# Second layer of a two-layer cross-attention: a group's value matmuls in one burst, and the first two heads' query scores one after the other

## The chip, the cores and the metric

The kernel runs on one core of one Trainium2 chip. The metric is the device time of one execution in microseconds (us).

## The reference, cut to what matters

Two layers of cross-attention are applied one after the other to 8 batches of 256 queries of width 160, with 20 heads of 8 dimensions. Each batch has a context of 512 tokens of width 256: 77 text tokens and 435 image tokens. Per layer and head, the text tokens and the image tokens are attended to separately, each with a softmax of its own, and the two results are added:

```python
q = split_heads(hidden @ Wq.T, H)
k, v = split_heads(text @ Wk.T, H), split_heads(text @ Wv.T, H)
out_text = merge_heads(softmax(q k^T * sm_scale) v)
k_ip, v_ip = split_heads(ip @ Wk_ip.T, H), split_heads(ip @ Wv_ip.T, H)
out_ip = merge_heads(softmax(q k_ip^T * sm_scale) v_ip)
out = (out_text + out_ip) @ Wo.T + bo + hidden
```

The first layer has an additional "semantic" term in its image scores and a mask on its image result. The second layer, which the change touches, is the code above.

## The kernel before, in words

After a preparation (keys and values of all batches), the kernel works through 16 items: the 8 batches of layer 0, then the 8 batches of layer 1 (the "second layer"). An item has 5 groups of 4 heads (HG = 4). Each engine has a program of its own, written out by hand; the engines meet at semaphores only, and each takes its instructions strictly in its own order. Within a group every program goes through 16 steps (`at` = 0 to 15), and constants at the head of the file say at which step a piece of work is issued; the second entry of each constant is for the second layer. A step is a place in the order of an engine, not a time.

The pieces of a group g in the second layer, engine by engine:

- **TensorE.** `by_query` (L699) makes the scores of a head of the group two ahead (g+2) with queries as rows: two matmuls of 96x512 for one head, into one of two PSUM banks (`by_query_bank[j % 2]`, j the head). They serve only to find each query's largest score. It waits until the head before the last one has been read out of that bank (`a_taken`). `by_key` (L728) makes the scores of group g itself with keys as rows, eight halves of two matmuls each, alternately into two banks; a half waits for the exponentials of the half two before it. `turn_max` (L769) transposes the split maxima of group g+1 and waits for GpSimd's last split instruction (`m_split`). `times_values` (L746) multiplies the exponentials of group g-1 by the values: 4 chunks of keys x 4 heads, fp32, 32 instructions, each head on 32 columns of the array. `turn_values` (L756) transposes that sum after ScalarE has copied it. Once per item, in its group 1, `turn_o` (L783) and `project_out` (L792) make the output projection of the item before.
- **VectorE.** `maxima` (L1065 for the text keys, L1076 for the image keys) takes the maxima of the four heads of g+2 at steps 3, 7, 10 and 14, one head after the other; the second instruction of a head raises `a_taken`. `weigh` (L1083, L1086) divides the turned sums of group g-1 at step 13, so between the third and the fourth head.
- **ScalarE.** `exponentials` (L933) at the even steps 0 to 14, `take_m_rows` (L946) at step 6, `copy_pv` (L951), which copies the sum of `times_values`.
- **GpSimd.** `split_max` (L501 to L508) splits the maxima of group g+1 into three bf16 parts in four instructions; it waits for all four heads of g+1 (`a_taken`), that is for the fourth head that VectorE took in the group before. `join` (L517, L520) follows `weigh`.
- **SyncE** sends the turned maxima back as extra rows of the queries (L376) and loads keys and queries.

The order of TensorE's program, which the change rearranges:

```python
for at in range(STEPS):
    for i in range(HALVES):
        if BY_KEY_AT[layer][i] == at:
            by_key(n, layer, g, i, slot)
    if at == TURN[layer] and not (final and g == NG - 1):
        turn_max(...)
    if at == PE_TURN_VALUES[layer] and before:
        turn_values(*before)
    for a in range(HALVES):
        if ahead and BESIDE[layer][a] == at:
            by_query(*ahead, a)
    if at == PE_TURN_O[layer] and g == 1 and y_here(n):
        turn_o(n - 1, layer_before)
    if before and at in PE_PV[layer]:
        times_values(*before, *(c for c in range(KC) if PE_PV[layer][c] == at))
```

The second-layer entries that stay as they are: `BY_KEY_AT` (0, 0, 4, 4, 8, 8, 12, 12), `TURN` 6, `PE_TURN_VALUES` 12, `DVE_MAX` (3, 7, 10, 14), `DVE_WEIGH` 13.

Of the kernel before, what the change touches and what calls it, by code (L numbers as in the profile page):

```python
# [45 lines left out]
STEPS = 2 * HALVES  # L46
TURN = (6, 6)
BY_KEY_AT = ((0, 2, 4, 6, 8, 10, 12, 14), (0, 0, 4, 4, 8, 8, 12, 12))
BESIDE = ((0, 3, 3, 4, 8, 9, 12, 14), (1, 1, 5, 5, 9, 9, 13, 13))
PE_TURN_O, PE_TURN_VALUES, PE_Q1 = ((9, 9), (15, 12), 15)  # L50
PE_PV = ((5, 5, 11, 11), (2, 2, 10, 10))
PE_OUT = (15, 14)
EXP_AT = ((8, 2, 4, 12, 15, 10, 12, 14), (0, 2, 4, 6, 8, 10, 12, 14))
ACT_TAKE, ACT_COPY, ACT_HI = ((6, 6), (11, 10), 15)
DVE_WEIGH, DVE_FINISH, DVE_REST = ((15, 13), 1, 15)
DVE_MAX = ((2, 4, 7, 8, 9, 9, 14, 15), (3, 7, 10, 14))
POOL_JOIN, POOL_SPLIT, POOL_PLACE, POOL_Q1 = ((0, 0), (0, 0), (0, 3), (0, 0))
# [21 lines left out]
def build(nc, x, xT, ctxT, mask, wk_text, wk_ip, wv_text, wv_ip, wq, wo, bo,  # L79
# [10 lines left out]
    with ExitStack() as ctx:  # L90
# [189 lines left out]
        def q1_here(n, layer):  # L280

            return (layer == 0 and not (isinstance(n, int) and n == 0)) or (isinstance(n, int) and n == B)
# [305 lines left out]
        def _(pe):  # L588
# [102 lines left out]
            def by_query(n, g, i):  # L691

                if i == 0:
                    pe.wait_ge(kq_in[g].sem, kq_in[g].at(n, 2))
                j, t = divmod(i, QT)
                if t == 0:

                    pe.wait_ge(a_taken.sem, a_taken.at(n, HG * g + j - 1))
                mm = pe.matmul(by_query_bank[j % 2][:, t, :], qs[0:MROW, g, j, t * P:(t + 1) * P],  # L699
                               ks[0:MROW, g, j, :], start=True, stop=True)  # L700
                if t == QT - 1:
                    mm.then_inc(a_ready.sem, 1)
# [34 lines left out]
            def times_values(n, g, *chunks):  # L737

                if 0 in chunks:
                    pe.wait_ge(probs_ready.sem, probs_ready.at(n, HALVES * (g + 1)))  # L740

                    pe.wait_ge(weighed_ready.sem, weighed_ready.at(n, g))
                    pe.wait_ge(v_placed.sem, v_placed.at(n, g + 1))
                for c in chunks:
                    for j in range(HG):
                        mm = pe.matmul(pv_bank[VW * j:VW * (j + 1), 0:S], vtile[:, g, c, j, :],  # L746
                                       probs[:, (HG * g + j) % RING, c * S:(c + 1) * S],
                                       start=(c == 0), stop=(c == KC - 1))
                if KC - 1 in chunks:
                    mm.then_inc(pv_ready.sem, 1)  # L750
# [21 lines left out]
            def turn_o(n, layer):  # L772

                pe.wait_ge(joined.sem, joined.at(n, 2 * NG))

                if n < ITEMS - 1:
                    pe.wait_ge(m_row_out.sem, m_row_out.at(n + 1, 3))
                pe.wait_ge(y_ready.sem, y_ready.at(n - 1, 1))
                if layer == 0:
                    pe.wait_ge(q1_rest.sem, q1_rest.at(n - 1, 1))  # L780
                for m in range(2):
                    for t in range(QT):
                        mm = pe.transpose(misc[:, m * S + t * P:m * S + (t + 1) * P],  # L783
                                          o_wide[:, t * C + m * P:t * C + (m + 1) * P], id_f[:, :])
                mm.then_inc(o_turned.sem, 1)
# [39 lines left out]
            def item(n, layer, slot):  # L825
# [3 lines left out]
                for g in range(NG):  # L829
                    ahead = (n, g + 2) if g + 2 < NG else (None if final else (n + 1, g + 2 - NG))  # L830
                    before = (n, g - 1) if g > 0 else (None if edge and n == 0 else (n - 1, NG - 1))
                    for at in range(STEPS):
# [10 lines left out]
# [7 lines that stand above are left out]
                        if at == PE_YT and g == 2 and q1_here(n, layer):  # L850
# [363 lines left out]
```

## Time and profile before

| what | us |
|---|---|
| median of 3 runs (815.15 to 815.32) | 815.16 |
| the profiled execution | 813.98 |
| its span in the profile | 812.2 |
| TensorE matmul busy / VectorE / ScalarE / GpSimd | 765.4 / 612.8 / 534.8 / 357.4 |

Busy times are of the whole span; the second layer takes about its last 287 us. A matmul row's end is modelled and matmuls overlap, so the start-to-start distances of TensorE's rows say more than their lengths. "Idle before" in square brackets is the time in which an engine had nothing to do, with what ended it.

### The profile page before, as it was taken

How to read it: one execution, taken by the hardware profiler on the slowest of the kernel's cores; microseconds unless marked ns; L12 is line 12 of the kernel's file. 1: busy time of each engine (PE TensorE's matmuls, PEld its weight loads, DVE VectorE, ACT ScalarE, POOL GpSimd, SP SyncE). 2: the span in 40 equal slices, each digit the busy share in tenths (PEclk: the TensorE clock that was granted, in tenths of full speed). 3: DMA queues.
4: the chain of work that ended last, by engine and by line, in shares of the span. 5: the costliest groups of instructions: out<-in, count | busy, mean ns of one | idle time of the engine just before them, and what ended most of it. 6: DMA issues, size and time to landing. Idle time of an engine off the chain costs nothing.

```text
span 812.2 us, 18625 instructions
## 1 busy us (share of the span) xinstructions
PE 765.4 (94%) x5872; PEld 418.0 (51%) x5872; DVE 612.8 (75%) x1569; ACT 534.8 (66%) x1139; POOL 357.4 (44%) x829
## 2 busy tenths in 40 slices
PE   5999999859999999999999999899999999999996
PEld 4667667514455455545454545454544545455453
DVE  5444454469989888989989898878788887878871
ACT  2444434318788788787877788767676677766764
POOL 1222222226676676776767675723233232322321
PEclk9999999969999999999999999999999999999999
DMA  8999999973243525344435341324232232332311
GB/s 233 345 316 308 307 297 334 320 255 105 78 129 93 153 67 163 86 124 122 112 107 143 102 123 53 102 74 127 68 93 77 69 91 71 91 90 75 90 30 29
DMA packets 94348, 114.80 MB, mean 141 GB/s; under 512 B 8349, under 2 KB 73885, under 8 KB 94237
## 3 DMA queue, kind: packets, MB, share of 16 engines
q1 hardware_dynamic: 94260, 113.72, 46.6%
q8 instruction: 44, 0.72, 0.4%
q14 instruction: 44, 0.35, 0.1%
HBM read 59.80 MB, written 49.96 MB: 135 GB/s over the span
## 4 chain that ended last, share of the span: by engine, by line
PE 44%; issue 24%; POOL 11%; DVE 9%; ACT 6%; SPq 3%; DMA 1%; POOLq 0%; DVEq 0%; ACTq 0%
PE pv_bank L746 15%; PE by_key L728 12%; PE by_query L699 8%; ACT probs L933 5%; DVE fused L1073 4%; POOL probs L474 3%; POOL probs L530 2%; PE by_key L733 2%; PE pv_bank L756 2%; SPq L343 1%; DVE mx L1065 1%; PE misc L792 1%; DVE probs L1102 1%; PE misc L783 1%; DVE weighed L1086 1%
## 5 line engine op out<-in xcount | busy, mean ns | idle before, releaser
L933 ACT ACTIVATE probs<-by_key 128x512 f32<-128x512 f32 x400 | 219.1, 588 | 57.9 <-PE by_key L728 49.0
L728 PE MATMUL by_key<-qs,ks 120*128 120x256 bf16 x1280 | 230.7, 276 | 16.4 <-DMA qs<-mrow 5.8
L699 PE MATMUL by_query<-ks,qs 96*128 96x512 bf16 x640 | 211.6, 386 | 7.6 <-DVE mx L1073 6.9
L933 ACT ACTIVATE probs<-probs 128x512 f32<-128x512 f32 x240 | 142.0, 623 | 53.4 <-DVE probs L1102 43.3
L728 PEld LDWEIGHTS by_key<-qs,ks 120*128 120x128 bf16 x1280 | 95.2, 98 | 153.8 <-issue 73.9
L746 PE MATMUL pv_bank<-probs,vtile 128*32 128x256 f32 x2560 | 171.1, 385 | 0.8 <-ACT probs L933 0.8
L1076 DVE TENSOR_REDUCE mx<-by_query 128x2 f32<-128x870 f32 x160 | 169.0, 1056 | 0.0
L517 POOL TENSOR_TENSOR weighed<-weighed,mask_sb 128x64 f32<-128x64 f32 x80 | 23.4, 292 | 246.1 <-DVE weighed L1086 246.1
L1065 DVE TENSOR_REDUCE mx<-by_query 128x2 f32<-128x154 f32 x320 | 100.7, 315 | 25.9 <-PE by_query L699 21.7
L746 PEld LDWEIGHTS pv_bank<-probs,vtile 128*32 128x32 f32 x2560 | 67.1, 109 | 85.9 <-issue 32.7
L1073 DVE CUSTOM_DVE_ANT_0 fused<-by_query,ctx_sb 128x435 bf16<-128x435 f32 x160 | 92.0, 605 | 0.0
L474 POOL TENSOR_TENSOR probs<-probs 128x512 bf16<-128x512 f32 x32 | 37.0, 1155 | 123.9 <-DVE probs L1029 123.9
L1073 DVE CUSTOM_DVE_ANT_0 fused<-by_query,sem_q 128x435 bf16<-128x435 f32 x144 | 82.8, 605 | 0.0
L699 PEld LDWEIGHTS by_query<-ks,qs 96*128 96x128 bf16 x640 | 60.1, 98 | 37.3 <-DVE mx L1073 16.6
L530 POOL TENSOR_TENSOR probs<-probs,sem_k 128x512 f32<-128x512 f32 x60 | 75.6, 1273 | 6.0 <-ACT probs L940 5.9
L530 POOL TENSOR_TENSOR probs<-probs,wv_sb 128x512 f32<-128x512 f32 x60 | 75.7, 1276 | 0.0
L940 ACT ACTIVATE probs<-by_key 128x512 f32<-128x512 f32 x120 | 69.5, 579 | 8.5 <-PE by_key L728 8.4
L1025 DVE TENSOR_TENSOR probs<-by_query,probs 128x512 f32<-128x512 f32 x32 | 22.1, 691 | 66.0 <-ACT probs L878 55.9
L951 ACT ACTIVATE sums<-pv_bank 128x256 f32<-128x256 f32 x80 | 30.7, 384 | 42.2 <-PE pv_bank L746 42.1
L733 PE MATMUL by_key<-sem_k,id_r 128*128 128x512 f32 x160 | 57.5, 440 | 0.0
L1102 DVE TENSOR_TENSOR probs<-by_key,wv_sb 128x512 f32<-128x512 f32 x60 | 39.5, 687 | 15.9 <-PE by_key L728 15.7
L1083 DVE RECIPROCAL inv<-pv_bank 128x16 f32<-128x16 f32 x80 | 20.4, 255 | 41.0 <-PE pv_bank L756 41.0
(117 smaller groups left out, 942.7 us busy)
## 6 DMA issues: line engine op xcount, KB each, us to landing
ks<-k_stack SPq DMA_DIRECT2D x80, 288.0 KB
k_stack<-probs SPq DMA_DIRECT2D x48, 384.0 KB, 4.7
qs<-q_stack SPq DMA_DIRECT2D x80, 144.0 KB
sem_k_dram<-probs SPq DMA_DIRECT2D x16, 512.0 KB, 4.6
sem_k<-sem_k_dram SPq DMA_DIRECT2D x12, 512.0 KB, 4.9
k_stack<-probs SPq DMA_DIRECT2D x48, 96.0 KB, 3.5
q_stack<-probs SPq DMA_DIRECT2D x24, 192.0 KB, 2.2
q_stack<-q_parts SPq DMA_DIRECT2D x24, 192.0 KB, 3.2
```

The lines of the kernel that those rows point to most:

```text
L474: pool.tensor_tensor(parts[u][:, 2, :], rest[u], parts[u][:, 1, :], ALU.subtract).then_inc(split_done.sem, 1)
L530: pool.tensor_tensor(probs[:, (HG * g + j) % RING, keys], probs[:, (HG * g + j) % RING, keys], sem_k32[slot][:, keys], ALU.add).then_inc(s ...
L699: mm = pe.matmul(by_query_bank[j % 2][:, t, :], qs[0:MROW, g, j, t * P:(t + 1) * P], ks[0:MROW, g, j, :], start=True, stop=True)
L728: mm = pe.matmul(o[:, c * S:(c + 1) * S], ks[0:KROWS, g, j, k * P:(k + 1) * P], qs[0:KROWS, g, j, :], start=(not here or c == 0), stop=not ...
L733: mm = pe.matmul(o[:, :], id_r[:, :], sem_k[slot][:, p, :], start=False, stop=(p == 1), skip_group_check=True)
L746: mm = pe.matmul(pv_bank[VW * j:VW * (j + 1), 0:S], vtile[:, g, c, j, :], probs[:, (HG * g + j) % RING, c * S:(c + 1) * S], start=(c == 0) ...
L933: act.activation(place, src, ACT.Exp, scale=SCALE).then_inc(probs_ready.sem, 1)
L940: act.activation(probs[:, (HG * g + j) % RING, part * 512:(part + 1) * 512], by_key_bank[i % 2][:, :], ACT.Copy).then_inc(s_copied.sem, 1)
L1065: dve.tensor_reduce(mx[:, g, :, 0, j], scores[:, :, 0:T], AX, ALU.max)
L1073: last = dve.tensor_tensor_reduce(discard[:, f0:f0 + L - T], scores[:, t, T:L], sem_q[slot][:, t, :], 1.0, -3.0e38, ALU.add, ALU.max, mx[: ...
L1076: last = dve.tensor_reduce(mx[:, g, :, 1, j], scores[:, :, T:L], AX, ALU.max)
L1102: dve.tensor_tensor(probs[:, (HG * g + j) % RING, keys], by_key_bank[i % 2][:, :], sem_k32[slot][:, keys], ALU.add).then_inc(s_added.sem, 1)
```

## The change

Three constants, each in its second-layer entry only:

```diff
-BESIDE = ((0, 3, 3, 4, 8, 9, 12, 14), (1, 1, 5, 5, 9, 9, 13, 13))
+BESIDE = ((0, 3, 3, 4, 8, 9, 12, 14), (1, 1, 1, 1, 9, 9, 13, 13))
-PE_PV = ((5, 5, 11, 11), (2, 2, 10, 10))
+PE_PV = ((5, 5, 11, 11), (7, 7, 7, 7))
-ACT_TAKE, ACT_COPY, ACT_HI = ((6, 6), (11, 10), 15)
+ACT_TAKE, ACT_COPY, ACT_HI = ((6, 6), (11, 7), 15)
```

TensorE's order within a group of the second layer goes from

by_key 0, 1; by_query head 0; values, chunks 0 and 1; by_key 2, 3; by_query head 1; turn_max; by_key 4, 5; by_query head 2; values, chunks 2 and 3; by_key 6, 7; turn_values; by_query head 3

to

by_key 0, 1; by_query heads 0 and 1; by_key 2, 3; turn_max; values, chunks 0 to 3; by_key 4, 5; by_query head 2; by_key 6, 7; turn_values; by_query head 3.

ScalarE's copy of the sum moves from behind the sixth exponential to between take_m_rows and the fifth. No instruction is added or removed, and VectorE's, GpSimd's and SyncE's programs stay as they are.

## Rows read from the trace of the kernel before

**Rows 1.** The page: TensorE's busy share and granted clock in 40 slices, in tenths.
```profile
PE   5999999859999999999999999899999999999996
...
PEclk9999999969999999999999999999999999999999
```

**Rows 2.** The chain that ended last, in order of time: start, length, what.
```profile
640.58 0.44 PE misc L783 x4
...
643.39 1.09 PE misc L792 x8
...
648.25 0.43 PE by_query L699 x2
648.68 1.00 PE pv_bank L746 x16
...
653.87 0.60 ACT probs L933
...
654.51 0.39 PE by_key L728 x2
```

**Rows 3.** Timeline of VectorE, 651 to 658.2 us: start, length, instruction, idle before.
```profile
651.23 0.31 DVE L1065 TENSOR_REDUCE mx<-by_query 128x2 f32<-128x154 f32 x1
651.46 1.05 DVE L1076 TENSOR_REDUCE mx<-by_query 128x2 f32<-128x870 f32 x1
652.43 0.31 DVE L1065 TENSOR_REDUCE mx<-by_query 128x2 f32<-128x154 f32 x1
...
654.02 0.32 DVE L1065 TENSOR_REDUCE mx<-by_query 128x2 f32<-128x154 f32 x1 [0.32 <-PE by_query L699]
...
655.38 0.32 DVE L1065 TENSOR_REDUCE mx<-by_query 128x2 f32<-128x154 f32 x1
...
657.32 0.26 DVE L1083 RECIPROCAL inv<-pv_bank 128x16 f32<-128x16 f32 x1 [0.65 <-PE pv_bank L756]
...
658.11 1.06 DVE L1076 TENSOR_REDUCE mx<-by_query 128x2 f32<-128x870 f32 x1
```

**Rows 4.** Timeline of GpSimd, the same stretch.
```profile
652.71 0.20 POOL L501 CAST mpart<-mx 128x16 bf16<-128x16 f32 x1 [0.62 <-DVE mx L1076]
...
653.65 0.22 POOL L508 TENSOR_TENSOR mpart<-mres,mpart 128x16 bf16<-128x16 f32 x1
```

**Rows 5.** Timeline of TensorE's matmuls, the same stretch.
```profile
652.94 0.61 PE L728 MATMUL by_key<-qs,ks 120*128 120x256 bf16 x4
653.39 0.60 PE L699 MATMUL by_query<-ks,qs 96*128 96x512 bf16 x2
653.92 0.29 PE L769 MATMUL misc<-id_b,mpart 128*128 128x128 bf16 x2
654.04 0.86 PE L728 MATMUL by_key<-qs,ks 120*128 120x256 bf16 x4
654.74 0.60 PE L699 MATMUL by_query<-ks,qs 96*128 96x512 bf16 x2
655.27 1.07 PE L746 MATMUL pv_bank<-probs,vtile 128*32 128x256 f32 x16
...
656.84 0.44 PE L756 MATMUL pv_bank<-id_f,sums 128*128 128x128 f32 x2
```

**Rows 6.** Timeline of ScalarE, the same stretch.
```profile
653.37 1.09 ACT L933 ACTIVATE probs<-by_key 128x512 f32<-128x512 f32 x2 [0.97 <-PE by_key L728]
...
656.41 0.38 ACT L951 ACTIVATE sums<-pv_bank 128x256 f32<-128x256 f32 x1 [0.74 <-PE pv_bank L746]
656.70 1.09 ACT L933 ACTIVATE probs<-by_key 128x512 f32<-128x512 f32 x2
```

**Rows 7.** Timeline of VectorE, early and late in the second layer: two fourth heads.
```profile
530.41 1.06 DVE L1076 TENSOR_REDUCE mx<-by_query 128x2 f32<-128x870 f32 x1
...
790.48 1.06 DVE L1076 TENSOR_REDUCE mx<-by_query 128x2 f32<-128x870 f32 x1
```

**Rows 8.** Timeline of TensorE at the kernel's end: the last group's values, all in one burst.
```profile
802.20 1.93 PE L746 MATMUL pv_bank<-probs,vtile 128*32 128x256 f32 x32 [0.79 <-ACT probs L933]
```

## The prediction, made before the changed kernel was run

> **What bounds the kernel now.** I read the page first. TensorE is busy for eight or nine tenths of nearly every slice [rows 1], so at first sight anything that packs TensorE's stream tighter should pay. The chain of waits, in order of time, is the second view. In the second layer it repeats with every group: TensorE's own work, broken once by ScalarE (a 0.60 us exponential, then a by_key half that had waited for it) [rows 2]. From one fourth head to the next VectorE row of the same kind, 651.46 to 658.11 us, the period is 6.65 us [rows 3]. The third view is the timeline of each engine through one such group, and it shows a second loop that lies close behind. VectorE has only two short idle times in the period, 0.32 us before the second head and 0.65 us before the reciprocal [rows 3]; and TensorE's turn_max stands behind GpSimd's split, which stands behind VectorE's fourth head [rows 3 to 5].
>
> I count from D, the end of the fourth head of the group ahead: 651.46 + 1.05 = 652.51 us [rows 3]. GpSimd starts its split at D + 0.20 and ends it at 653.65 + 0.22 = D + 1.36 [rows 4]. turn_max starts at D + 1.41, by_key 4 and 5 at D + 1.53, by_query of the third head at D + 2.23 [rows 5]. VectorE starts that head at D + 2.87, and the reciprocal, held up by turn_values, at D + 4.81; the next D is 658.11 + 1.06 = 659.17 us, D + 6.66 [rows 3]. What the reader is to see: whatever TensorE puts between turn_max and by_query of the third head lies on this loop, and only the 0.65 us of idle time before the reciprocal can take it up.
>
> **The change, part by part.**
>
> *The values' second half leaves its place behind by_query of the third head.* Two halves as now cost 1.00 us each on the chain [rows 2]. The one burst of 32 in the trace lasts 1.93 us, a half of 16 lasts 1.07 [rows 5, 8]: the second 16 add only 0.86, so the burst takes about 1.00 + 0.86 = 1.86 us to the next matmul. The step into a half costs 0.10 more: a by_query pair counts 0.43 us on the chain [rows 2], and from such a pair's start to the values' it is 0.53 (654.74 to 655.27) [rows 5]. So on TensorE's own account a group saves about 0.14 + 0.10 = 0.24 us. The Trainium skill has the same in a rule (TensorEngine Tiling, Key Properties): changing the tiling mode, as between the values' 32-column tiles and the full array, drains the engine, so one burst instead of two pays half the changes. By that rule alone the kernel becomes faster; the rows agree that such a change costs something, and it stands below as a rival.
>
> *The whole burst now stands between turn_max and by_key 4 and 5, so ahead of by_query of the third head.* The first half used to run in the time in which TensorE would have waited for GpSimd's split; now it comes after that wait. From D: turn_max at 1.41 as now (the split is started by the same D, and nothing TensorE does earlier can hasten it); values at 1.41 + 0.12 + 0.10 = 1.63, where 0.12 is 653.92 to 654.04 [rows 5]; by_key 4 and 5 at 1.63 + 1.86 = 3.49; by_query of the third head 0.45 later (652.94 to 653.39) [rows 5], at 3.94; VectorE on it 0.64 later (654.74 to 655.38) [rows 3, 5], at 4.58, instead of 2.87. A head takes VectorE 1.20 us before the next instruction can start (651.23 to 652.43) [rows 3], so the reciprocal could start at 5.78.
>
> *turn_values comes with by_key 6 and 7 only, and these now hang on exponentials that can't start before the burst is over.* by_key 4 starts at 3.49, its exponential 0.43 later (652.94 to 653.37) [rows 5, 6], at 3.92; the copy of the sum, moved ahead of it, starts within 0.14 us of the burst's end and holds ScalarE for 0.29 (656.41 to 656.70) [rows 6], which ends at the same 3.92, so I cost that move at nothing (without that cover, up to 0.1). Two exponentials take 1.09 [rows 6]: 5.01. by_key 7 follows 0.05 later (653.37 + 1.09 = 654.46 to 654.51) [rows 2, 6], and turn_values 0.3 to 0.45 after that (one half's two matmuls and the step to fp32; not shown without a wait before, so between 0.2 and 0.55). The reciprocal starts 0.48 after turn_values (656.84 to 657.32) [rows 3, 5]: at 5.9. This is a little later than 5.78, and it decides. From the reciprocal to the next D it is 1.85 us (657.32 to 659.17) [rows 3]. The next D is at **7.75**, against 6.65: **1.10 us more in each group**.
>
> *The second head's scores move from step 5 to step 1.* They need the bank that the fourth head leaves at D. In the new order TensorE is ready for them at about D + 7.1 (turn_values at 5.42, some 0.4 for it, 0.43 for by_query, 0.45 for by_key 0 and 1, 0.43 for the first head), so it waits some 0.6 us for the next D, with by_key 2 and 3, turn_max and the burst queued behind. This wait costs nothing: from D the scores take 0.05 + 0.43, by_key 2 and 3 take 0.45, together 0.93, and turn_max can't start before 1.41. So this edit is hidden behind GpSimd's split by 0.48 us, and I give it 0; if that cover were gone, each 0.1 us by which the pair came later would cost 0.1.
>
> *What is absorbed.* TensorE then idles about 0.6 us ahead of the pair and 0.48 ahead of turn_max. Where turn_o (0.44) and project_out (1.09) stood on the chain [rows 2], once per item, they now fall into by_key 6's wait and into these idle times: 0.44 fits between 3.94 + 0.43 and 5.06, and 1.09 into 0.6 + 0.48, just. So group 1 of an item costs 7.75 as the others do.
>
> *The sum.* From D of the first item's group 0 (530.41 + 1.06 = 531.47) to D of the last item's group 2 (791.54) there are 37 groups in 260.07 us, 7.03 in the mean because of the projections [rows 7]. At 7.75 they take 286.75: +26.7 us. The first group starts from the first layer's D and comes out within 0.1 us of now. The last two groups have no group ahead; there the burst delays by_key 4 to 7 and so the last exponentials: the last burst starts 802.20 - 791.54 = 10.66 us after the last D now [rows 7, 8], and by the same steps at about 12.25: +1.6. In all **+28.3 us**. Against the profiled execution's own 813.98 us (span 812.2) that is 842.3; its median stands 1.2 us higher, at 815.16, and gives 843.5. I say **843**. The bounds: with the reciprocal at 5.78 and no cost of stepping into the burst a group takes 7.53, which gives 835; with the burst at twice 1.00 and turn_values 0.1 later it takes 7.99, which gives 853.
>
> **The rivals.**
>
> *A, faster: TensorE's stream is the bound, as its full slices say.* For it: the chain is TensorE nearly throughout [rows 2]. Against it: VectorE's idle time of 0.97 us per period can't take up a third head that is 1.71 us later. Without that loop, by_key 3 would wait for two exponentials (1.5 us from by_key 0), then come 0.22 for its matmuls, 0.22 for turn_max, 1.86, the 0.43 + 1.09 + 0.05 to by_key 7, and from there some 1.2 to the next by_key 0: 6.6 us, the period of now. Only the projections of an item, 1.5 us on the chain now, would half fall into waits: some 0.4 us in each of 8 items, 812 us; with all of 0.24 x 40 groups on top of the median, 805.6. It decides only if VectorE could start the third head by D + 3.6, 1.20 before the reciprocal of now. Chance 0.05.
>
> *B, no change: a wait takes the place of the one removed.* The ScalarE wait at by_key 5 goes, the one at by_key 7 comes, and the period stays 6.65: 815 us. It needs the same slack as A. Chance 0.03.
>
> *C, slower but less: the bank is what decides, not the split.* If turn_max could start right behind by_key 3 at D + 0.94, the loop would be 7.75 - 0.48 = 7.27, 0.24 over the mean of now: 37 x 0.24 + 1.6 = 10.5 us more, 826. Against it: turn_max waited for GpSimd in the group read, starting 0.05 after the split's end [rows 4, 5]. Chance 0.03.
>
> *D, much slower: the idle times lower TensorE's clock.* At 1.2 instead of 2.4 GHz the stretch from turn_max to VectorE's third head, 3.2 us, doubles: some 118 us more, 960. Against it: in the first slice TensorE is busy for only five tenths, and the granted clock stays at nine tenths or more, the level of 2.4 GHz [rows 1]. Chance 0.02.
>
> **How the numbers follow.** The forecast has 0.87, and its bounds 835 to 853 hold some nine tenths of it; that is the range, with A to D left out. About 0.2%, 1.6 us, is what a measurement of this kernel can tell from no change. Faster 0.05 (A), same 0.03 (B), slower 0.92 (forecast, C, D).
>
> **What would show it.** In the changed trace a second-layer group should take 7.75 us from fourth head to fourth head, group 1 as the others. VectorE should idle about 2 us before the third head, released by by_query, and little before the reciprocal. TensorE should wait about 0.6 us for VectorE at by_query of the second head and about 0.5 us for GpSimd at turn_max. The burst should last 1.93 us. I am wrong if the period is set by a wait elsewhere: if turn_max no longer waits for GpSimd (C), or if VectorE reaches the third head with no idle time (A, B).

## The result, and the profile after

The changed kernel takes 842.87 us (median of 4 runs, 841.46 to 843.82), against 815.17 before: a ratio of 1.0338, 95% interval 1.0323 to 1.0353. The forecast was 843, slower. That its sum is so close is luck in part: three of its terms erred, in opposite directions; they are taken apart below. The profiled execution took 843.48 us, with a span of 841.7. Ratios here and below count only executions at the usual granted clock, which leaves out two of e5's four.

The chain of waits of the changed kernel, in order of time, over one group of the second layer; its columns are those of [rows 2]:

```profile
662.34 0.98 DVE mx L1076
...
663.51 0.21 POOL mpart L501
...
664.45 0.23 POOL mpart L508
...
664.73 0.28 PE misc L769 x2
665.02 1.86 PE pv_bank L746 x32
666.88 0.54 PE by_key L728 x4
667.42 0.45 PE by_query L699 x2
667.89 0.32 DVE mx L1065
...
669.45 0.29 DVE weighed L1086
```

ScalarE has gone from it. The chain now runs round the loop of the prediction: fourth head, GpSimd's split, turn_max, the burst, by_key 4 and 5, the third head's scores, the third head, weigh, and the next fourth head.

VectorE's timeline over the next group, to be held against [rows 3]:

```profile
669.88 1.06 DVE L1076 TENSOR_REDUCE mx<-by_query 128x2 f32<-128x870 f32 x1
...
675.52 0.32 DVE L1065 TENSOR_REDUCE mx<-by_query 128x2 f32<-128x154 f32 x1 [2.19 <-PE by_query L699]
...
676.73 0.25 DVE L1083 RECIPROCAL inv<-pv_bank 128x16 f32<-128x16 f32 x1
...
677.51 1.05 DVE L1076 TENSOR_REDUCE mx<-by_query 128x2 f32<-128x870 f32 x1
```

TensorE's matmuls in the same group, against [rows 5]:

```profile
671.00 0.60 PE L699 MATMUL by_query<-ks,qs 96*128 96x512 bf16 x2 [0.70 <-DVE mx L1076]
...
672.36 0.28 PE L769 MATMUL misc<-id_b,mpart 128*128 128x128 bf16 x2 [0.32 <-POOL mpart L508]
672.57 1.93 PE L746 MATMUL pv_bank<-probs,vtile 128*32 128x256 f32 x32
674.44 0.61 PE L728 MATMUL by_key<-qs,ks 120*128 120x256 bf16 x4
674.89 0.60 PE L699 MATMUL by_query<-ks,qs 96*128 96x512 bf16 x2
...
676.24 0.39 PE L756 MATMUL pv_bank<-id_f,sums 128*128 128x128 f32 x2
```

And its weight loads, of which one matters, the second half of by_key 6 and 7, which waited for the sixth exponential:

```profile
676.00 0.11 PEld L728 LDWEIGHTS by_key<-qs,ks 120*128 120x128 bf16 x2 [0.37 <-ACT probs L933]
```

With D = 669.88 + 1.06 = 670.94 the steps are, forecast in brackets: turn_max D + 1.42 (1.41), burst 1.63 (1.63), by_key 4 3.50 (3.49), by_query of the third head 3.95 (3.94), VectorE on it 4.58 (4.58), the reciprocal 5.79 (5.78 by the third head, 5.9 by turn_values), the next D 7.62 (7.75). The period is 677.51 - 669.88 = 7.63 us, where it was 6.65. VectorE's only idle time in it is the 2.19 us before the third head. TensorE waits 0.70 us for VectorE at the second head's scores and 0.32 us for GpSimd at turn_max (0.6 and 0.5 were expected).

The end of the kernel differs in a way that the order alone does not give. The table of stretches for the changed kernel has, in each line, the stretch and its length, the busy time of TensorE, of its weight loads, of VectorE, ScalarE and GpSimd, then TensorE's granted clock (1.00 is 2.4 GHz) and two columns of DMA:

```profile
816.00:820.00 4.00, 2.77 (x29) 1.32 (x32) 0.27 (x1) 1.56 (x4) 0.84 (x4) 0.76 0.04 12
...
825.00:832.00 7.00, 5.54 (x78) 2.96 (x76) 0.55 (x2) 3.71 (x8) 1.49 (x4) 1.00 0.01 2
...
835.00:841.60 6.60, 3.08 (x12) 2.29 (x10) 0.49 (x1) 0.64 (x2) 0.00 (x0) 0.51 0.08 25
```

And the last stretch of the kernel before:

```profile
806.00:812.00 6.00, 2.01 (x12) 1.53 (x12) 0.49 (x1) 0.64 (x2) 0.44 (x2) 1.00 0.09 27
```

The last projection of the kernel before stands in that stretch:

```profile
807.96 1.35 PE L792 MATMUL misc<-wo_sb,oT 128*128 128x160 f32 x8 [0.73 <-ACT oT L957]
```

TensorE's matmuls at the changed kernel's end, to be held against [rows 8]:

```profile
817.69 0.28 PE L769 MATMUL misc<-id_b,mpart 128*128 128x128 bf16 x2 [1.14 <-POOL mpart L508]
817.91 3.55 PE L746 MATMUL pv_bank<-probs,vtile 128*32 128x256 f32 x32
...
830.38 1.93 PE L746 MATMUL pv_bank<-probs,vtile 128*32 128x256 f32 x32 [0.79 <-ACT probs L933]
...
836.31 2.50 PE L792 MATMUL misc<-wo_sb,oT 128*128 128x160 f32 x8 [0.73 <-ACT oT L957]
```

One burst there takes 3.55 us instead of 1.93, and the last projection 2.50 us instead of 1.35. The granted clock of the projection's stretch is 0.51, the level of 1.2 GHz, where it was 1.00 before.

**Where the 29.5 us between the two spans went.** The first and the last fourth head of the 37 groups that [rows 7] bound are, in VectorE's timeline of the changed kernel:

```profile
531.91 1.05 DVE L1076 TENSOR_REDUCE mx<-by_query 128x2 f32<-128x870 f32 x1
...
815.22 1.06 DVE L1076 TENSOR_REDUCE mx<-by_query 128x2 f32<-128x870 f32 x1
```

- The 37 groups take 816.28 - 532.96 = 283.32 us, 7.66 each in the mean, instead of 260.07: +23.3.
- What comes ahead takes 532.96 instead of 531.47: +1.5.
- What comes behind takes 841.7 - 816.28 = 25.42 instead of 812.2 - 791.54 = 20.66: +4.8. Of this, 830.38 - 816.28 = 14.10 us up to the last burst instead of 10.66 hold the slow burst's 1.62 and 1.8 for the order; the remaining 1.3 follow the last burst, at the lower clock.

The medians lie 27.7 us apart, so some 1.8 of the 29.5 belong to these two executions and not to the change.

### The profile page after: what moved, and what is told of

Its sections match the earlier page's. It is cut to its first block, busy times and chain, and to the rows that moved or that the text cites. A ratio compares the mean times of both kernels' runs of the same rounds, so it can differ in the third digit from the quotient of the medians.

```text
span 841.7 us, 18625 instructions
## 1 busy us (share of the span) xinstructions
PE 762.9 (91%) x5872; PEld 425.1 (51%) x5872; DVE 605.5 (72%) x1569; ACT 540.1 (64%) x1139; POOL 358.3 (43%) x829
## 4 chain that ended last, share of the span: by engine, by line
PE 31%; issue 24%; DVE 22%; POOL 14%; SPq 3%; ACT 3%; POOLq 1%; DMA 1%; DVEq 0%; ACTq 0%
PE pv_bank L746 14%; DVE mx L1076 9%; PE by_key L728 7%; DVE fused L1073 4%; PE by_query L699 4%; DVE mx L1065 4%; POOL probs L474 3%; POOL probs L530 2%; DVE weighed L1086 2%; ACT probs L933 2%; PE by_key L733 2%; PE misc L769 2%; POOL mres L503 2%; POOL mpart L508 2%; DVE inv L1083 1%
## 5 line engine op out<-in xcount | busy, mean ns | idle before, releaser
L728 PE MATMUL by_key<-qs,ks 120*128 120x256 bf16 x1280 | 228.0, 275 | 16.9 <-ACT probs L940 4.1
L728 PEld LDWEIGHTS by_key<-qs,ks 120*128 120x128 bf16 x1280 | 97.5, 98 | 160.4 <-issue 58.2
L746 PE MATMUL pv_bank<-probs,vtile 128*32 128x256 f32 x2560 | 164.4, 386 | 0.8 <-ACT probs L933 0.8
L746 PEld LDWEIGHTS pv_bank<-probs,vtile 128*32 128x32 f32 x2560 | 71.7, 110 | 67.0 <-issue 15.6
L699 PEld LDWEIGHTS by_query<-ks,qs 96*128 96x128 bf16 x640 | 57.5, 98 | 73.3 <-DVE mx L1076 34.0
L1102 DVE TENSOR_TENSOR probs<-by_key,sem_k 128x512 f32<-128x512 f32 x60 | 39.5, 687 | 13.6 <-PE by_key L728 13.2
```

Of the source, the lines that this page charges most:

```text
L728: mm = pe.matmul(o[:, c * S:(c + 1) * S], ks[0:KROWS, g, j, k * P:(k + 1) * P], qs[0:KROWS, g, j, :], start=(not here or c == 0), stop=not ...
L1102: dve.tensor_tensor(probs[:, (HG * g + j) % RING, keys], by_key_bank[i % 2][:, :], sem_k32[slot][:, keys], ALU.add).then_inc(s_added.sem, 1)
```

## The experiments

Each edit is to the changed kernel, unless another is named. All ratios are to the kernel before, with 95% intervals.

**The burst alone (e1).**

```diff
-BESIDE = (..., (1, 1, 1, 1, 9, 9, 13, 13))
+BESIDE = (..., (1, 1, 5, 5, 9, 9, 13, 13))
```

> The burst of 32 stays between turn_max and by_key 4 and 5, the copy stays with it; the second head's scores go back to step 5. My theory: the loop from fourth head to fourth head runs through GpSimd's split, turn_max, the burst and the third head, and the pair at step 1 is hidden behind the split, so the period stays at 7.63 us and the time within 1 us of the changed kernel, about 842. Rival: the wait of the second head's scores for their bank is what costs; then the period falls by 0.7 us (the wait that TensorE shows there), 37 x 0.7 = 26 us, to about 816.

Measured: 843.04 us (839.36 to 845.85), 1.0332 (1.0295 to 1.0369). VectorE's third heads:

```profile
668.93 0.32 DVE L1065 TENSOR_REDUCE mx<-by_query 128x2 f32<-128x154 f32 x1 [2.18 <-PE by_query L699]
...
676.55 0.32 DVE L1065 TENSOR_REDUCE mx<-by_query 128x2 f32<-128x154 f32 x1 [2.18 <-PE by_query L699]
```

The period is 7.62 us. The second head's place costs nothing beside the burst; the rival, the wait for the bank, falls for this order. What the pair at step 1 does bring is small: without it an item's projections lengthen one group to 7.83 us, and the 37 groups take 285.21 instead of 283.32. The profiled executions come out alike since e1's end is 1.7 us shorter; no burst ran slow there.

**The pair alone (e2).**

```diff
-PE_PV = (..., (7, 7, 7, 7))
+PE_PV = (..., (2, 2, 10, 10))
-ACT_TAKE, ACT_COPY, ACT_HI = ((6, 6), (11, 7), 15)
+ACT_TAKE, ACT_COPY, ACT_HI = ((6, 6), (11, 10), 15)
```

> The values go back to two halves at steps 2 and 10 and the copy to step 10; the first two heads' scores stay side by side. My theory: the pair alone moves the first half and by_key 2 and 3 behind D. From D: second head's scores to 0.49, first half to 1.59, by_key 2 and 3 to 2.04, by_key 5 behind two exponentials at 3.2, by_query of the third head at 3.4, VectorE on it at 4.0, and the second half puts the reciprocal at about 5.9 to 6.0, so the period is 7.75 to 7.85 us and the time 843 to 848: as slow as both edits together, though neither is there twice. Rival: the burst is the whole cost, and without it the kernel is back at 815.

Measured: 852.12 us (850.9 to 853.12), 1.0449 (1.0432 to 1.0466). VectorE's fourth heads, from the group ahead of an item's projections on:

```profile
651.28 1.06 DVE L1076 TENSOR_REDUCE mx<-by_query 128x2 f32<-128x870 f32 x1
...
659.55 1.05 DVE L1076 TENSOR_REDUCE mx<-by_query 128x2 f32<-128x870 f32 x1
...
667.64 1.06 DVE L1076 TENSOR_REDUCE mx<-by_query 128x2 f32<-128x870 f32 x1
...
675.47 1.05 DVE L1076 TENSOR_REDUCE mx<-by_query 128x2 f32<-128x870 f32 x1
```

The ordinary period is 7.83 us, as expected. The time is 4 us above the expected range, since here the projections are not absorbed: they lengthen two groups of an item to 8.27 and 8.09 us, 0.7 us in each item. So each edit alone is as slow as the two together or slower. Their costs do not add.

**A shorter split (e3).** GpSimd's later two instructions are left out in the second layer, and with them the two lower parts of the maxima.

```diff
+if n >= B:
+    pool.tensor_tensor(r1, mxg, part(0), ALU.subtract).then_inc(s, 3)
+    return
 pool.tensor_tensor(r1, mxg, part(0), ALU.subtract).then_inc(s, 1)
```

> The changed kernel, but in the second layer GpSimd's split does only its first two instructions (the second raises the semaphore by three); the maxima are then rounded, which leaves the later two parts of the split out. My theory: turn_max can start at D + 0.94, behind by_key 3, instead of D + 1.41; the loop becomes 7.16 us, 37 x 0.47 = 17 us less: 825 to 826. Rival: turn_max's wait for GpSimd is only where TensorE happens to stand, and something else (the bank, ScalarE) sets the period: then the time stays within 3 us of 842.

Measured: 824.47 us (822.35 to 825.54), 1.0114 (1.0098 to 1.0131). VectorE's fourth heads (this kernel's lines stand 3 further down):

```profile
667.71 1.06 DVE L1079 TENSOR_REDUCE mx<-by_query 128x2 f32<-128x870 f32 x1
...
674.85 1.05 DVE L1079 TENSOR_REDUCE mx<-by_query 128x2 f32<-128x870 f32 x1
```

The period is 7.14 us, where 7.16 was expected: GpSimd's split is on the loop, and behind it, 0.47 us earlier, stands the pair's own path. The time is half a us below the expected range. The 37 groups account for 15.3 us of the difference between the profiled executions; the last projection is back at 1.35 us here.

**The burst ahead of by_key 2 and 3 (e4).**

```diff
-BESIDE = (..., (1, 1, 1, 1, 9, 9, 13, 13))
+BESIDE = (..., (1, 1, 5, 5, 9, 9, 13, 13))
-PE_PV = (..., (7, 7, 7, 7))
+PE_PV = (..., (2, 2, 2, 2))
-ACT_TAKE, ACT_COPY, ACT_HI = ((6, 6), (11, 7), 15)
+ACT_TAKE, ACT_COPY, ACT_HI = ((6, 6), (11, 3), 15)
```

> One burst of 32 as in the change, but at step 2, ahead of by_key 2 and 3, where the first half stood; the second head's scores at step 5 as before, the copy at step 3. My theory: a single burst is not the cost, its place behind turn_max is. Ahead of D it costs TensorE 1.86 us where the two halves cost 2.00, and ScalarE's chain from the burst's end gives a period of about 6.63 us: 812 to 816. Rival: one burst starves ScalarE or VectorE wherever it stands; then 830 or more.

Measured: 818.73 us (817.95 to 820.05), 1.0043 (1.0029 to 1.0058), 2.7 us above the range. The period is 6.87 us instead of 6.63. The waits of this kernel from 535 to 800 us (total, times, longest) hold one that I had not counted, that of the next group's first by_key for the turned maxima's way through memory:

```profile
PEld by_key L728 <- DMA qs<-mrow: 21.0, 30, 0.9
```

It is not the whole of the miss: in the profiled execution the 37 groups take 2.4 us more than before, and the end 1.9 us more, with the last projection at 2.50 us.

**The same with the maxima taken earlier (e6).** Edit to e4:

```diff
-TURN = (6, 6)
+TURN = (6, 4)
-ACT_TAKE, ACT_COPY, ACT_HI = ((6, 6), (11, 3), 15)
+ACT_TAKE, ACT_COPY, ACT_HI = ((6, 4), (11, 3), 15)
```

> The kernel with one burst at step 2, with turn_max and ScalarE's take_m_rows moved from step 6 to step 4. My reading of that kernel: it missed my 6.63 us by 0.24 because the next group's first by_key waits for the DMA of the turned maxima (21 us in 30 waits). Taking the maxima 0.4 us earlier should remove that wait: a period of 6.63 to 6.70 us and 810 to 814, at or a little below the kernel before. Rival: ScalarE's chain from the burst's end sets 6.87 as well; then 817 to 820 again.

Measured: 814.57 us (813.83 to 815.15), 0.9994 (0.9980 to 1.0009). VectorE's fourth heads:

```profile
670.77 1.06 DVE L1076 TENSOR_REDUCE mx<-by_query 128x2 f32<-128x870 f32 x1
...
677.43 1.06 DVE L1076 TENSOR_REDUCE mx<-by_query 128x2 f32<-128x870 f32 x1
```

The period is 6.66 us and the DMA wait is gone. A single burst costs nothing; its place behind turn_max does. It gains nothing in an ordinary group either, although it is shorter than two halves. TensorE waits for ScalarE once in a group here, at by_key 5:

```profile
674.57 0.39 PE L728 MATMUL by_key<-qs,ks 120*128 120x256 bf16 x2 [0.34 <-ACT probs L933]
```

Whether it is this wait that takes up the saving was not tested. Over the 37 groups the kernel gains 1.3 us (258.75 instead of 260.07), in the groups with the projections, and loses as much at its end, where the last projection takes 2.26 us.

**Weigh behind the fourth head (e5).**

```diff
-DVE_WEIGH, DVE_FINISH, DVE_REST = ((15, 13), 1, 15)
+DVE_WEIGH, DVE_FINISH, DVE_REST = ((15, 15), 1, 15)
```

> The changed kernel, with VectorE's weigh moved from step 13 to step 15, behind the fourth head. My theory: the 0.57 us of weigh lies on the loop; without it the fourth head starts as soon as its scores are there, D + 6.15 instead of 6.34 by the changed kernel's rows, so the period falls only to 7.43 or so (the scores come next), 37 x 0.2 = 7 us less: about 835 to 836. Rival: weigh is covered by the wait for the fourth head's scores already, and nothing moves: 842.

Measured: 1.0756 (1.0731 to 1.0782); its runs lie far apart, from 875.51 to 897.6 us, with the mean granted clock between 0.984 and 0.961. Neither expectation held. GpSimd's timeline and the turn_max behind it, in a stretch whose granted clock is 1.00:

```profile
802.15 0.29 POOL L517 TENSOR_TENSOR weighed<-weighed,mask_sb 128x64 f32<-128x64 f32 x1 [6.98 <-DVE weighed L1086]
...
802.79 0.20 POOL L501 CAST mpart<-mx 128x16 bf16<-128x16 f32 x1
...
804.01 0.28 PE L769 MATMUL misc<-id_b,mpart 128*128 128x128 bf16 x2 [1.40 <-POOL mpart L508]
```

The join waits for weigh and stands ahead of the split in GpSimd's queue, so turn_max starts 2.50 us after the fourth head's end at 801.51 instead of 1.42. I had asked who waits for weigh, but not what is queued behind the one who waits. In that stretch the reciprocals of this kernel follow each other after 8.52 us:

```profile
801.43 0.25 DVE L1083 RECIPROCAL inv<-pv_bank 128x16 f32<-128x16 f32 x1
809.95 0.25 DVE L1083 RECIPROCAL inv<-pv_bank 128x16 f32<-128x16 f32 x1
```

At that period the 37 groups alone lift the changed kernel's 842.87 us to some 875; its shortest run took 875.51.

**The same with the join behind the split (e10).** Edit to e5:

```diff
-POOL_JOIN, POOL_SPLIT, POOL_PLACE, POOL_Q1 = ((0, 0), (0, 0), (0, 3), (0, 0))
+POOL_JOIN, POOL_SPLIT, POOL_PLACE, POOL_Q1 = ((0, 2), (0, 0), (0, 3), (0, 0))
```

> The changed kernel with weigh at step 15 and GpSimd's join moved from step 0 to step 2, behind its split. My theory: weigh at step 15 alone was so slow because the join, which waits for weigh, stands ahead of the split in GpSimd's queue and delayed turn_max from D + 1.41 to D + 2.49, and the longer idle time of TensorE brought the lower clock. With the join behind the split turn_max is back at D + 1.41, the period is 7.43 to 7.5 and the time 834 to 838, with no clock drop before the end. Rival: weigh behind the fourth head is slow for another reason; then it stays above 845.

Measured: 832.92 us (831.51 to 836.33), 1.0233 (1.0207 to 1.0259). The reciprocals:

```profile
650.82 0.25 DVE L1083 RECIPROCAL inv<-pv_bank 128x16 f32<-128x16 f32 x1
...
658.26 0.25 DVE L1083 RECIPROCAL inv<-pv_bank 128x16 f32<-128x16 f32 x1
```

The period is 7.44 us, as expected: the queue was the reason in e5 (7.44 and the 1.08 by which turn_max came later there make its 8.52), and weigh lies on the changed kernel's loop, with 0.2 of its 0.57 us. The time is 1 us below the expected range.

**The copy back at step 10 (e8).**

```diff
-ACT_TAKE, ACT_COPY, ACT_HI = ((6, 6), (11, 7), 15)
+ACT_TAKE, ACT_COPY, ACT_HI = ((6, 6), (11, 10), 15)
```

> The changed kernel with ScalarE's copy of the sum back at step 10, behind the sixth exponential. I costed the copy's move at nothing, hidden by the third head. With the copy late, turn_values waits for it: two exponentials, then 0.38 us of copy, so the reciprocal about 0.1 us later than the third head allows: 37 x 0.1 = 4 us more at most, 843 to 847. Rival: the copy's place matters more, as the exponentials behind it shift as well: above 848, or it gains: below 841.

Measured: 844.86 us (841.32 to 845.69), 1.0358 (1.0334 to 1.0382), which overlaps the changed kernel's interval. VectorE's fourth heads:

```profile
670.58 1.05 DVE L1076 TENSOR_REDUCE mx<-by_query 128x2 f32<-128x870 f32 x1
...
678.25 1.05 DVE L1076 TENSOR_REDUCE mx<-by_query 128x2 f32<-128x870 f32 x1
```

The period is 7.67, 0.04 more. The copy's move is worth next to nothing, as costed.

**The old order in the last two groups (e7).**

```diff
-if before and at in PE_PV[layer]:
-    times_values(*before, *(c for c in range(KC) if PE_PV[layer][c] == at))
+pv = (2, 2, 10, 10) if final and g >= 3 else PE_PV[layer]
+if before and at in pv:
+    times_values(*before, *(c for c in range(KC) if pv[c] == at))
...
-if at == ACT_COPY[layer] and g > 0:
+copy = 10 if n == ITEMS - 1 and g >= 3 else ACT_COPY[layer]
+if at == copy and g > 0:
```

> The changed kernel, with the last item's groups 3 and 4 in the old order (halves at steps 2 and 10, copy at 10). By the changed kernel's rows its end, from the last fourth head on, is 4.8 us longer than before, 1.8 from the order and 3.0 from TensorE's lower clock in that stretch. If the lower clock follows from the longer waits there, both parts go and the time is 838 to 839; if only the order's part goes, 840.5 to 841.5; if neither, 842 to 843.

Measured: 838.22 us (836.97 to 839.31), 1.0284 (1.0267 to 1.0301). TensorE's last projection:

```profile
830.95 1.35 PE L792 MATMUL misc<-wo_sb,oT 128*128 128x160 f32 x8 [0.73 <-ACT oT L958]
```

It is back at 1.35 us. The end takes 20.68 us, where it took 20.66 in the kernel before, and the median fell by 4.65: both parts of the 4.8 us went, as in the first of the three cases. That the longer waits were the reason for the clock does not follow. e2 has the same old order in its last two groups, takes the same 10.66 us from its last fourth head to its last burst, and its last projection ran slow:

```profile
844.79 2.50 PE L792 MATMUL misc<-wo_sb,oT 128*128 128x160 f32 x8 [0.73 <-ACT oT L957]
```

**The same tail on e6 (e9).** The edit of e7, made to e6.

> The kernel with one burst at step 2 and turn_max and take_m_rows at step 4, with the last item's groups 3 and 4 in the old order of the values and the copy. That kernel took as long as before, and its last 20 us ran at a granted clock of about 0.8. If the old order at the end brings the clock back there, as it did in the changed kernel, 2 to 3 us go: 811.5 to 813, below the kernel before. Rival: the clock at the end follows from something else, and the time stays within 1 us of 814.6.

Measured: 815.14 us (814.11 to 817.02), 0.9999 (0.9987 to 1.0011). The expected gain did not come. TensorE's last projection, at a granted clock of 0.66 from 806 us on:

```profile
807.63 1.90 PE L792 MATMUL misc<-wo_sb,oT 128*128 128x160 f32 x8 [0.73 <-ACT oT L958]
```

So, as in e2, the old order of the last two groups does not by itself keep the clock up. No version tried beats the kernel before.

## Why the prediction came out as it did

The parts miss by -3.4 us at the loop, +1.5 at the start and +3.2 at the end, and nearly cancel. That is luck, not insight.

- **The loop** was right in its path and its side. e3 (the split), e10 (weigh) and e4 with e6 (the burst's place) each moved one piece of it, and the period followed within 0.03 us of what was expected, but for the DMA wait in e4 and the join in e5. Rivals A and B fall with it: VectorE had no slack for the third head.
- **The loop's last term was mis-sized.** I let turn_values decide, 0.36 us behind by_key 7, and put the period at 7.75. turn_values came 0.24 us behind it (676.00 to 676.24), the reciprocal started no later than the third head allowed, and the period is 7.63, or 7.66 in the mean. Over 37 groups that is 3.4 us too much: 23.3, not 26.7.
- **The start was wrong.** The first group was to cost nothing. Its turn_max starts 2.51 us after its D (524.25 us) instead of 1.41:

```profile
526.76 0.28 PE L769 MATMUL misc<-id_b,mpart 128*128 128x128 bf16 x2 [0.67 <-POOL mpart L508]
```

Coming from the first layer, weigh is still done at step 15 there, behind the fourth head, and the join for it stands ahead of the split. It is e5's mechanism, and I read past it. In e10, with the join behind the split, this turn_max starts without a wait, and the group takes 7.69 us instead of 8.71. The kernel before has the same late split, but TensorE was not yet there. This makes 0.6 of the 1.5 us; the other 0.9 were there before the second layer began, and the change does not touch that part: in e7, whose program is the same up to the last item, the first of the 37 groups starts 1.8 us earlier than here.

- **The end was too small.** I had 1.6 us for the order, which measured 1.8. I gave TensorE's lower clock 0.02, as a rival for the whole layer (D). It did not come in the 37 groups, but it came at the end and cost 2.9 us. My reason against it was weak by its own rows: in the first slice TensorE is busy for five tenths and the granted clock is at nine, but in the ninth slice it is busy for five tenths too, and the granted clock is at six [rows 1]. Whether the change brought the lower clock to the end stays open, as e2 and e7 show.
- **The pair at step 1** costs nothing next to the burst (e1): as predicted. The prediction did not say that it would cost the whole amount without the burst (e2), since it only asked what the edit adds to the other.
- **What is absorbed** held: a group with an item's projections takes 7.63 us like the others. Three of the 37 groups are longer, 8.33, 7.97 and 7.69 us.
- **Rival C** is what e3 made true: with the split out of the way it took 824.47 us, and C had said 826. The periods agree less well, 7.14 and C's 7.27 us.
- **The rule on tiling modes** (the Trainium skill, TensorEngine Tiling, Key Properties) fits the burst's own rows, 1.93 us for 32 against twice 1.07 for 16. No shorter time followed from it: e6 saves changes of mode in each group and takes as long as the kernel before.

## What to carry to other kernels

Where engines pass work round a loop, look for the period of the loop and not for the busiest engine: a piece of TensorE work that is moved from one side of a wait to the other can cost up to its whole length, less the slack on the loop, even if TensorE itself does less. Here a burst of 1.86 us put the third head 1.71 us later and made the period 0.98 us longer. Undo edits one at a time before saying which one costs: here each alone was as slow as both. When a step is moved, also look at what is queued behind whoever waits for it.

## What the runs showed of the hardware that was not expected

TensorE's granted clock fell inside some of these kernels, and the idle time just before does not settle when. In the changed kernel a burst behind 1.14 us of idle time took 3.55 us. In e1 the same burst, in the same place and behind the same 1.14 us, took 1.93:

```profile
819.43 0.28 PE L769 MATMUL misc<-id_b,mpart 128*128 128x128 bf16 x2 [1.14 <-POOL mpart L508]
819.64 1.93 PE L746 MATMUL pv_bank<-probs,vtile 128*32 128x256 f32 x32
```

In e5, whose TensorE waits 1.40 us in each group, the granted clock of a stretch lay between 0.87 and 1.00. The Trainium skill (TensorE: Matmul & The Clock Gate, Part 1) has a clock of two levels, of which activity releases the higher; the rows have the two levels, 3.55 and 1.93 us for the same burst. What tells a stretch at the lower clock from one at the higher here stays open. The last projection took 1.35 us in the kernel before, e3, e7 and e10, 2.50 in the changed kernel, e1, e2, e4, e5 and e8, and something between in e6 and e9. The kernel before, e2 and e7 have the same order there. A run that fills the waits with matmuls was not tried.
